# Indexed DMAs of a four-layer graph kernel without a bound on their index

**Profile.** One profiled execution on the slowest core, in us unless ns is written; L12 is line 12 of the kernel. 1 busy time (PEld: TensorE's weight loads), 2 busy tenths in 40 slices (PEclk: granted clock), 3 DMA queues, 4 the chain that ended last, 5 costly groups with the idle time before them and its releaser, 6 DMA issues. The chain is left out here.

```text
span 7295.6 us, 132687 instructions
## 1 busy us (share of the span) xinstructions
PE 5057.3 (69%) x33115; PEld 3516.6 (48%) x33116; DVE 3842.7 (53%) x17648; ACT 1997.1 (27%) x5522; POOL 5169.6 (71%) x4249
## 2 busy tenths in 40 slices
PE   2666666666666677707999933950399995799995
PEld 1555555555555555504555532840255553455554
DVE  6786666677777777663243265322623425324325
ACT  2233333444444555532111000320311111211103
POOL 1788888888888888826777756147677775677773
PEclk6888888888888888858999966975699997899998
DMA  9666666666766776767776511741456563566562
GB/s 230 66 75 72 71 76 78 85 86 92 95 96 97 100 105 107 110 194 247 244 240 200 183 38 60 208 130 49 154 189 199 192 197 120 191 193 199 193 196 83
DMA packets 947045, 1010.43 MB, mean 138 GB/s; under 512 B 212803, under 2 KB 830889, under 8 KB 946592
## 3 DMA queue, kind: packets, MB, share of 16 engines
q0 software_dynamic: 308320, 270.50, 27.8%
q1 hardware_dynamic: 284610, 545.10, 23.1%
q10 hardware_dynamic: 353662, 189.69, 8.9%
HBM read 641.73 MB, written 345.71 MB: 135 GB/s over the span
## 5 line engine op out<-in xcount | busy, mean ns | idle before, releaser
L796 POOL DMA_INDIRECT sums<-work,idx x1564 | 2472.4, 1581 | 614.1 <-issue 300.4
L763 POOL DMA_INDIRECT work<-table,src_t x2097 | 2107.1, 1005 | 663.1 <-issue 633.2
L1311 PE MATMUL pp<-shared 128*128 128x504 bf16 (+6 forms) x10584 | 2063.1, 349 | 326.4 <-DMA shared<-counts 203.5
L1311 PEld LDWEIGHTS pp<-shared 128*128 128x128 bf16 x10584 | 1012.7, 100 | 1206.7 <-issue 258.2
L1745 DVE TENSOR_TENSOR acc<-acc,pp 128x80 f32 x525 | 125.0, 238 | 1306.0 <-PE pp L1294 1290.4
L1209 PE MATMUL pp<-acc 128*128 128x130 f32 x3128 | 535.5, 323 | 359.6 <-ACT work L960 359.6
L1294 PE MATMUL pp<-work 128*128 128x80 f32 x4194 | 582.5, 284 | 265.9 <-DMA work<-table,src_t 171.4
L1294 PEld LDWEIGHTS pp<-work 128*128 128x128 f32 x4194 | 552.9, 199 | 394.6 <-DMA work<-table,src_t 265.4
L1209 PEld LDWEIGHTS pp<-acc 128*128 128x128 f32 x3128 | 468.3, 228 | 378.1 <-issue 378.1
L977 ACT ACTIVATE shared<-pp 128x490 bf16<-128x490 f32 (+11 forms) x1128 | 570.5, 548 | 129.4 <-PE pp L1248 96.7
L960 ACT ACTIVATE work<-pp 128x520 f32<-128x520 f32 x391 | 235.8, 603 | 1238.5 <-DMA sums<-work,idx 1230.9
(11 more groups left out here) (328 smaller groups left out, 6942.5 us busy)
## 6 DMA issues: line engine op xcount, KB each, us to landing
shared<-counts SPq DMA_DIRECT2D x126, 882.0 KB
shared<-counts SPq DMA_DIRECT2D x126, 840.0 KB
work<-table,src_t POOLq DMA_INDIRECT x2097
shared<-counts SPq DMA_DIRECT2D x42, 798.0 KB
shared<-counts SPq DMA_DIRECT2D x42, 787.5 KB
shared<-counts SPq DMA_DIRECT2D x42, 735.0 KB
shared<-counts SPq DMA_DIRECT2D x42, 714.0 KB
expert_rows<-zeros ACTq DMA_DIRECT2D x66, 392.0 KB
```

Source lines behind the costliest of these rows:

```text
L763: pool.indirect_dma_start(out=msg[:, i % SLOTS, k, :], out_offset=None, in_=table, in_offset=bass.IndirectOffsetOnAxis(ap=src_t[:, at:at + ...
L796: pool.indirect_dma_start(out=sums0[table], out_offset=bass.IndirectOffsetOnAxis(ap=picked, axis=0), in_=rows, in_offset=None, bounds_chec ...
L1311: i = pe.matmul(bank[c][:, 0:COLS[n]].rearrange("p (k w) -> p k w", w=PACK * w), x3[:, b % 2, h, part3, :], ring[:, q % RING, 0:TB * COLS[ ...
```

**Timings so far.**

| what | value |
|---|---|
| median of 3 runs | 7902.05 us (7891.26 to 7905.01) |
| span of the profiled execution, first to last instruction | 7295.6 us |
| time of the profiled execution beyond its span | not recorded |
| POOL busy | 5169.6 us, 71% of the span |
| PE (TensorE) busy | 5057.3 us, 69% |
| DVE (VectorE) busy | 3842.7 us, 53% |
| ACT (ScalarE) busy | 1997.1 us, 27% |

**Computes.**

```python
x = layernorm(x + L0(x, src, dst, edge_weight))   # weighted midpoint: segment_sum(w[e] * g[dst[e]] by src[e]), then norms
x = layernorm(x + L1(x, src, dst, ...))           # graph convolution, then a mixture of 64 experts, top 2, capacity 782
x = layernorm(x + L2(x, src, dst))                # scaled sums of neighbours
x = layernorm(x + L3(x, edge_index, ...))         # sums of neighbours, two dense products
# layer 0 sums the row of dst[e] into the row src[e]; layers 1 to 3 sum the row of src[e] into dst[e]:
agg = segment_sum(x[src], dst)
# experts of layer 1: pairs beyond an expert's capacity are dropped
slot = eid * C + where(valid, pos, 0); buf = zeros.at[slot].add(...); y_pairs = y[slot] * valid
```

**Change tried.** The gathers (in the main loop), the scatter-adds and the fetches are issued without `bounds_check` and without `oob_is_err`. The sends keep theirs. So do the gathers in the branch for far edges (lines 778 to 781), which doesn't run with these inputs. Nothing else differs.

```diff
@@ gather(layer), main loop
                         pool.indirect_dma_start(
                             out=msg[:, i % SLOTS, k, :], out_offset=None, in_=table,
-                            in_offset=bass.IndirectOffsetOnAxis(ap=src_t[:, at:at + 1], axis=0),
-                            bounds_check=NPAD - 1, oob_is_err=False).then_inc(msg_in[i % SLOTS], 16)
+                            in_offset=bass.IndirectOffsetOnAxis(ap=src_t[:, at:at + 1], axis=0)).then_inc(msg_in[i % SLOTS], 16)
@@ add_rows(rows, picked, table, done)
                     out=sums0[table], out_offset=bass.IndirectOffsetOnAxis(ap=picked, axis=0), in_=rows, in_offset=None,
-                    bounds_check=NPAD + P - 1, oob_is_err=True, compute_op=ALU.add).then_inc(done, 16)
+                    compute_op=ALU.add).then_inc(done, 16)
@@ fetch(b, s, turn)
                             out=slot[:, 2 * s + k, j, :], out_offset=None, in_=expert_rows,
-                            in_offset=bass.IndirectOffsetOnAxis(ap=fetch_row[:, s, 2 * j + k:2 * j + k + 1], axis=0),
-                            bounds_check=NE * CROWS - 1, oob_is_err=False).then_inc(k_in[s], 16)
+                            in_offset=bass.IndirectOffsetOnAxis(ap=fetch_row[:, s, 2 * j + k:2 * j + k + 1], axis=0)).then_inc(k_in[s], 16)
```

**Estimate beforehand.** The prediction took POOL, issuing indexed DMAs back to back, to bound 5985 us of the 7295.6 us span. Savings of 23 us (layer 0), 31 (gathers) and 3 (fetches), 58 together, gave 7902 - 58 = 7844 us, range 7700 to 7920.

**Effect.** New time over old: 0.9904, so faster.

The changed kernel takes 7829.18 us (median; 7824.76 to 7831.72) against 7903.53 us (7891.26 to 7906.69). The ratio is 0.9904, 95% interval 0.9892 to 0.9917, 74 us less. The forecast of 7844 us came within 15 us, and its range (7700 to 7920) held. The terms of its sum did not.

What follows compares the result with a forecast made beforehand.

Steps and rivals of the forecast that it cites:

- What bounds the kernel: Stages with indexed DMAs: POOL issuing them back to back, 5985 us of 7295.6; TensorE close behind in gather stages.
- The wait that changes place: Gathers: the wait for `summed` moves from MOVE to DMA at about 520 places; priced at nothing.
- The rival built on it: Each step's first gather: gap 0.57 us instead of 0.30, 140 us more, kernel at 7984 us; chance 0.12.
- The MOVE priced at nothing: POOL's queue: the 29 ns register move before each indexed DMA lies under DMAs already queued; saves zero.
- The check at 15 ns: All 3857 gathers, scatter-adds and fetches: dropping the bound check saves 15 ns each, 58 us together.
- the ordinary case: Check's price per indexed DMA: 15 ns taken, with ends of 0 and 50 ns.
- The term of 3 us for the fetches: Fetch stage: 196 fetches, each 15 ns shorter without the check, give 3 us.
- The sum: Check savings of 23 us in layer 0, 31 in the gather stages, 3 in the fetches: 58 us together.
- no change: Rival for all three kinds: the check may be made anyway or ride in existing steps; 7902 us, chance 0.37.
- the large gain: Rival: check costs some 100 ns per indexed DMA; 344 us less, 7558 us, chance 0.09.
- The rule of the Trainium skill: POOL's queue: a waiting DMA sits in its own queue while the sequencer fetches on, so the slower case falls away.

Runs made afterwards that it cites:

- the earlier trace rows: Profiled execution of the unchanged kernel that the prediction read: span 7295.6 us, gather stages of 914 to 917 us; median of its runs 7902 us.
- the second run: The unchanged kernel run once more with a profile, nothing changed: 7918.9 us.
- run 70: Not a run number: the words are "second run", then "70 to 73 steps"; the unchanged kernel once more with a profile, 7918.9 us.
- a kernel at 0.9946: Unchanged kernel with every bound and MOVE, but the MOVE ahead of the wait, so a step's first gather carries it: 0.9946 of the unchanged kernel.
- the wait stands apart: Changed kernel with each gather step's wait for TensorE on an instruction of its own ahead of the first gather: 1.0038 of the unchanged kernel.
- the light kernels: Unchanged and changed kernels, each without the middle bf16 part of the dense products of layers 1 to 3: 7849.3 and 7800.6 us.

**Why the forecast came out near, and which steps failed.**

- **What bounds the kernel.** "The whole stage is POOL issuing gathers back to back" was true of the execution read the earlier trace rows and of no other one seen since. In the second run POOL waits 151 + 155 + 140 = 446 us beyond its gap, five to six steps ahead of TensorE. One row could have raised the doubt: a median 606 us above the span, which the prediction left as it was. It was not time around the span, since elsewhere span and run agree to 1.6 us.
- **The wait that changes place** is the step that failed: "POOL was released by TensorE for 8.5 us in all, so the wait is nearly always over when the queue comes to it; I price it at nothing". In the unchanged kernel's second run 70 to 73 steps a stage really waited, and the move was worth 45 us (7836.48 for 7881.28) to 60 us (7847.36 for 7907.46) with the bound in place. The rival built on it had the place right and the sign wrong: it took the gap to grow to 0.57 us, while the start after a signal fell from 777 to 258 ns.
- **The MOVE priced at nothing** held as far as the MOVE itself goes: 2097 of them in a kernel at 0.9946, with the gap at 0.30 us.
- **The check at 15 ns** was mis-sized: 53 ns for gathers and fetches, just past the 50 of the ordinary case, and nothing for the scatter-adds. And it was multiplied with the wrong stages. Layer 0, where POOL sets the pace, was to give 23 us and its DMA got no shorter; the gathers, to give 31 us, freed 2097 x 0.053 = 111 us of a POOL that was ahead in any case: it waits 31 us longer (477 us beyond the gap after, 446 before), and the other 81 left with the shorter stages, which are as short where the gathers keep the bound and carry their wait (3102 and 3123 us for the three, 3109 after the change), and longer where they take 944 ns and the wait stands apart (3164). The term of 3 us for the fetches can't be told from 0.
- **The sum.** 58 us were forecast from the check and 74 came, most of them from the wait (45 to 60 us where it alone was moved); the kernels whose gathers carry the wait gained 54 to 74 us without a bound and 45 to 60 with it, on different chips, so a share of the check is not shown. The figure was near by luck of its terms. Of the rivals, no change is what layer 0 and the fetches show; the large gain falls, since the gathers' check takes 53 ns, not 100, and those 53 ns brought nothing where the wait stood apart.
- **The rule of the Trainium skill** in "Perfetto Trace Analysis", section "DMA Instruction — SWDGE (GPSIMD)", draws such a DMA as decoded before it waits. The runs agree: 777 - 258 = 519 ns are saved, near the 0.57 us that the queue needs to take a gather. The trace of the second run shows the same in place: the step's second MOVE starts 0.54 us after the first. An instruction behind a waiting MOVE, or behind a wait of its own, has that time still to come.

**What stays open.** POOL is 25 us ahead, so a start that comes 0.52 us sooner should not reach TensorE through the data. That the stages get shorter with it is shown: the three together are 3102 to 3123 us long in five kernels whose gather carries the wait, 3187 to 3203 in five executions in which a MOVE does, and 3164 with the wait apart (the light kernels left out). By which path is not shown. TensorE's share is seen. Of the 81.5 us, 50 are less busy time of TensorE in the rows above, with as many matmuls; and the time in the three stages at the lower of its two granted levels (0.5 in the trace's clock records) adds up to 633 to 665 us where a MOVE carries the wait and 618 with the wait apart, but to 524 to 556 us where the gather does. Also open is why TensorE does not keep the pace of the earlier trace rows. There its signals come 14 ns after the matmul's recorded end; in the gather stages of the other runs a median 0.5 to 2.5 us after it.

**What to carry to other kernels.**

Look at what carries a wait, not only at what waits: an argument that needs a register move of its own can take the wait away from the DMA, and after every real wait the queue then still has to take the DMA (0.5 us here); setting the register once, or ahead of the wait, keeps the bound and gives most of the gain (60 and 45 us of 74). Before pricing a faster instruction, look whether its engine runs ahead of its consumer or behind it in the stage: count the filled buffers between the two, and don't trust a view of waits alone, since signals can be missing from a trace. And where the profiled span and the timed runs are far apart, find out in which stages before making a sum against that span.

**What the runs showed of the hardware.**

- A bound that skips costs POOL 53 ns in a 128-row gather (997 to 944 ns), one that reports 66 (1010); in a plain 128-row write the reporting one costs 43 ns by the medians of one run (1015 to 972), and in scatter-adds of one form nothing (1547 with it, 1547 and 1552 without).
- An indexed DMA starts 258 ns after the signal it waits for itself, 777 ns after one that a MOVE ahead of it waited for, and 794 ns after one that a wait instruction ahead of it took.
- With a quarter fewer matmuls in the gather stages the granted clock was 0.80 instead of 0.90, and layer 2's stage was 26 us shorter of 1068.
- One profiled execution of the unchanged kernel held 99% of its gathers' landing signals and was 622 us shorter than another, which held 23%; no run shows why.
